# Order of VectorE, GpSimd and SyncE in a vision tower with attention and routed experts: turn of the centred tokens, sum with beta

**Profiler page.** The page is one execution under the profiler, slowest core; times in us unless marked ns, Lnnn a source line. Parts: engine busy times, 40 slices in busy tenths (PEclk is TensorE's granted clock), DMA queues, the critical chain, the costliest instruction groups (busy, mean ns, idle before and its releaser), DMA issues.

```text
span 582.3 us, 10934 instructions
## 1 busy us (share of the span) xinstructions
PE 553.1 (95%) x3020; PEld 271.9 (47%) x3020; DVE 474.9 (82%) x1427; ACT 289.3 (50%) x856; POOL 390.8 (67%) x393
## 2 busy tenths in 40 slices
PE   6889999999999999999999999999999999999995
PEld 5765254444535444453544445354454534444353
DVE  4988989797988979798897979879797996858463
ACT  2575343636555363654536365463536545364461
POOL 1449567693948759394875939588493957859571
PEclk9999999999999999999999999999999998999999
DMA  6100240614326061432605144250524316050301
GB/s 203 38 2 0 52 118 10 127 52 99 87 50 137 8 133 47 95 92 45 143 6 123 58 85 104 38 148 4 113 71 89 81 29 140 2 97 34 64 34 37
DMA packets 113326, 42.15 MB, mean 72 GB/s; under 512 B 100977, under 2 KB 101618, under 8 KB 113138
## 3 DMA queue, kind: packets, MB, share of 16 engines
q1 hardware_dynamic: 112802, 41.14, 30.9%
q10 hardware_dynamic: 432, 0.32, 0.2%
q0 software_dynamic: 32, 0.00, 0.0%
HBM read 25.24 MB, written 16.19 MB: 71 GB/s over the span
## 4 chain that ended last, share of the span: by engine, by line
PE 55%; DVE 21%; ACT 12%; issue 7%; POOL 4%; DMA 1%; POOLq 0%; DVEq 0%; ACTq 0%
PE ps L1266 37%; ACT xn L615 6%; PE py L1279 5%; ACT yn L654 4%; DVE topi L890 3%; PE ps L1224 3%; DVE halves L851 2%; DVE gap L884 2%; PE ps L1198 2%; PE ps L1147 2%; DVE hc L787 2%; DVE top L878 2%; DVE ss L799 2%; DVE ht L915 2%; DVE stats L859 1%
## 5 line engine op out<-in xcount | busy, mean ns | idle before, releaser
L508 POOL TENSOR_TENSOR hg<-rl,gt 128x512 f32<-128x512 f32 x192 | 237.4, 1276 | 14.2 <-ACT rl L664 14.1
L944 DVE SCALAR_TENSOR_TENSOR hg<-ps,nb,gt 128x512 f32<-128x512 f32 x320 | 220.8, 744 | 8.9 <-PE ps L1266 2.2
L1266 PE MATMUL ps<-xs,w1f 64*128 64x512 f32 x1024 | 227.0, 596 | 0.2 <-ACT rl L664 0.2
L1279 PE MATMUL py<-hg,w2s 128*64 128x512 f32 x960 | 211.9, 594 | 0.0
L664 ACT ACTIVATE rl<-ps,b1s 128x512 f32<-128x512 f32 x192 | 131.7, 687 | 106.1 <-PE ps L1266 105.4
L1266 PEld LDWEIGHTS ps<-xs,w1f 64*128 64x128 f32 x1024 | 106.5, 188 | 110.1 <-issue 103.2
L1279 PEld LDWEIGHTS py<-hg,w2s 128*64 128x64 f32 x960 | 67.6, 137 | 130.1 <-issue 128.5
L640 ACT ACTIVATE sq<-yc 128x64 f32<-128x64 f32 x120 | 28.9, 242 | 93.0 <-DVE yc L983 93.0
L491 POOL TENSOR_TENSOR yg<-yn,vectors_sb 128x512 f32<-128x512 f32 x15 | 19.0, 1267 | 68.5 <-ACT yn L654 68.5
L479 POOL TENSOR_TENSOR shift<-nmean,rstd 128x8 f32<-128x8 f32 x16 | 3.3, 204 | 63.4 <-DVE rstd L865 63.4
L615 ACT ACTIVATE xn<-h,shift,rstd 128x64 f32<-128x64 f32 x128 | 44.2, 427 | 1.5 <-POOL shift L479 1.5
(11 more groups left out here) (120 smaller groups left out, 591.1 us busy)
## 6 DMA issues: line engine op xcount, KB each, us to landing
gt<-gates_turned SPq DMA_DIRECT2D x120, 64.0 KB, 2.3
xin<-in_patches SPq DMA_DIRECT2D x16, 256.0 KB, 3.8
y_mem<-y SPq DMA_DIRECT2D x60, 64.0 KB, 2.2
f<-y_mem SPq DMA_DIRECT2D x15, 256.0 KB, 3.4
out<-res SPq DMA_DIRECT2D x15, 256.0 KB, 3.7
x_mem<-x SPq DMA_DIRECT2D x56, 64.0 KB, 2.5
xs<-x_mem SPq DMA_DIRECT2D x14, 256.0 KB, 2.9
tokens_mem<-ht SPq DMA_DIRECT2D x52, 64.0 KB, 2.2
```

Source lines behind the costliest of these rows:

```text
L508: nc.gpsimd.tensor_tensor(hg[g % GRING][:, :], rl[n % RRING][:, :], gt[par][:, tile_of(q)], ALU.mult).then_inc(gated_pool, 1)
L944: nc.vector.scalar_tensor_tensor(hg[g % GRING][:, :], ps[bank_of(g)][:, :], nb1[:, c:c + 1], gt[par][:, tile_of(q)], ALU.max, ALU.mult).th ...
L1266: nc.tensor.matmul(ps[bank_of(g)][:, :], w1f[rows, c * P:(c + 1) * P], xs[par][rows, :], start=True, stop=True).then_inc(s_done, 1)
L1279: last = nc.tensor.matmul(py[tile * C:(tile + 1) * C, :], w2s[:, c * C:(c + 1) * C], hg[(g + tile) % GRING][:, :], start=c == 0, stop=c == ...
```

**Starting point.**

| what | value |
|---|---|
| time, median of 3 (lowest to highest) | 583.12 us (582.68 to 584.27) |
| the profiled execution: its own time, its span | 584.13 us, 582.3 us |
| granted TensorE clock, mean | 0.996 |
| TensorE matmuls (PE) busy | 553.1 us, 95% of the span |
| VectorE (DVE) busy | 474.9 us, 82% |
| GpSimd (POOL) busy | 390.8 us, 67% |
| ScalarE (ACT) busy | 289.3 us, 50% |
| one step in the middle (logits to logits, 260.93 to 295.07 us) | 34.14 us |

**Task.**

```python
h = einsum('bnk,ek->bne', patches, W) + b + pos_embed
# attention on the normalised tokens (x = _layernorm(h)), 8 heads of 8 channels
k = _ln(qkv, kln_weight, kln_bias, headc)   # centred and scaled within each head
v = _ln(qkv, vln_weight, vln_bias, headc)
kv = einsum('bhnd,bhne->bhde', k, v) / N
h = h + einsum('bhnd,bhde->bhne', qkv, kv) + x
# experts on x = _layernorm(h)
topk_vals, topk_idx = top_k(x @ gate_w + gate_b, 2)
hid = relu(einsum('bsh,ehf->bsef', x, w1) + b1)
expert_out = einsum('bsef,efh->bseh', hid, w2) + b2
moe = sum(softmax(topk_vals) * expert_out[topk_idx])
y = x + moe
h = h + _layernorm(y) * gamma + beta
```

**Change tried.** On VectorE `turn_tokens_32`, the 32x32 transpose of the centred tokens of image s+3, moves from behind `center_heads` to behind `normalise_heads`. On GpSimd `add_beta`, which adds beta to the second residual stream of image s+2, moves from the end of the step to directly behind `center_tokens`. On SyncE the tokens' way to memory moves behind the gates' way back, and the tokens' way back moves behind the starts of the x and y transfers.

```diff
@@ SyncE @@
                 if has(s + 1):
                     gates_to_memory(s + 1)
-                if has(s + 3):
-                    tokens_to_memory(s + 3)
                 if has(s + 1):
                     gates_from_memory(s + 1, 1 - par)
                 if has(s + 3):
-                    tokens_from_memory(s + 3)
+                    tokens_to_memory(s + 3)
                 if has(s + 2):
                     x_to_memory(s + 2)
                 if has(s + 1):
                     y_to_memory(s)
+                if has(s + 3):
+                    tokens_from_memory(s + 3)
                 if has(s + 2):
                     x_from_memory(s + 2, par)
@@ GpSimd @@
                 if has(s + 3):
                     center_tokens(s + 3)
                 if has(s + 2):
+                    add_beta(s + 2)
                     shift_again(s + 2)
                 if has(s - 1):
                     times_gamma(s - 1)
                     add_residual(s - 1)
-                if has(s + 2):
-                    add_beta(s + 2)
@@ VectorE @@
                 if has(s + 3):
                     center_heads(s + 3)
-                    turn_tokens_32(s + 3)
                 if has(s + 2):
                     statistics(s + 2, 0)
                     statistics(s + 2, 1)
@@
                     normalise_heads(s + 3)
+                    turn_tokens_32(s + 3)
                 if has(s + 2):
                     turn_x_32(s + 2)
```

**Outcome.** Faster: a run takes 1.5% less time than it did.

| | before | after |
|---|---|---|
| time, median (lowest to highest) | 583.69 us (582.68 to 584.31), 4 runs | 574.54 us (574.21 to 574.86), 4 runs |
| the profiled execution: its own time, its span | 584.13 us, 582.3 us | 574.86 us, 573.1 us |
| granted TensorE clock, mean | 0.996 | 0.997 |

The ratio is 0.9845, with a 95% interval of 0.9827 to 0.9863: about 9 us less.

A forecast was written before the change was run, and what follows sets the result against it. TensorE was taken to bound the kernel, with one hole behind the Gram matmuls; 12 to 13 steps at 0.58 us, 7.0 to 7.5 us, lead from 583.1 to a predicted 576.0 us, range 573.5 to 580.5.

The forecast's parts named there:

- 0.70 us transpose of the centred tokens: VectorE, ahead of statistics and sums of squares: moving it lets ScalarE's copy of the Gram matrix start up to 0.70 us earlier.
- the end of the Gram matmuls caps the gain: TensorE, middle step: the copy cannot start before these matmuls end, leaving about 0.3 us of hole; gain about 0.58 us.
- 12 to 13 steps at 0.58 us, 7.0 to 7.5 us: TensorE's hole behind the Gram matmuls: the whole summed gain, from 583.1 to about 576 us.
- may bring the next norms forward a little more: GpSimd: the 1.33 us sum with beta leaves the start of weighing; small unsized gain, capped by the Gram matmuls.
- have many microseconds to spare: Token transfers behind the later transpose: their data are wanted only by the next attention, so no cost was expected.
- The strongest way to the other side: VectorE's head-mean subtraction waits another 1.33 us, ScalarE ends 0.63 us later, about 591 us; chance of slower 0.09.

**Why the prediction was right, and what it left out.**

The main cause: TensorE is busy in all of a step except for a hole behind the Gram matmuls, where it waits for ScalarE's copy of the Gram matrix. The change made that copy ready when the Gram matmuls end, so the hole shrank from about 0.96 to 0.31 us in eleven steps, 11.4 to 4.1 us over the whole kernel, and the time went from 583.69 to 574.54 us.

- That the 0.70 us transpose of the centred tokens stood in the way of the statistics, and through them of ScalarE's copy, was right: with the late transpose alone the wait for the copy was 0.31 us in every step. The transpose landed where VectorE had waited 1.09 us for the normalised tokens; it now waits 0.47 us there. With only the sum with beta moved it was 0.61 us in a middle step.
- That the end of the Gram matmuls caps the gain and leaves a hole of about 0.3 us was right: 0.31 us. The term of the sum was "12 to 13 steps at 0.58 us, 7.0 to 7.5 us"; the waits fell by 7.3 us. The steps were not alike (0.31 and 0.57 us in the first two, 0.94 to 0.97 in the others), so the gain was 0, 0.26 and eleven times about 0.65 us; the mean served.
- What the sum lacked, in the profiled executions, is a term of 1.7 us; the predicted 576 us were 1.5 us too many. In the last step with a Gram matrix the kernel before had two holes close together, 0.96 and 0.31 us, and behind them the granted clock was 0.62 from 484.6 to 488 us: the hidden layer there took 15.70 us instead of 14.00. With the smaller hole it took 14.00 us. With the transpose moved in this step alone the layer was also back at 14.00 us, and the time fell by 0.9 to 2.3 us, where the hole alone gives 0.56. That the holes brought the clock down is not shown: with the whole change except SyncE's order, which stayed as before, it fell behind stops of 1.63 to 2.65 us inside four hidden layers, and not behind stops of 2.40 and 2.51 us in two others. It is also open in how many of the timed executions of the kernel before it fell. The row of the granted clock on the page before has one digit under 9, in the slice from 480 to 495 us; the prediction did not look there.
- The prediction gave the sum with beta a small part: it "may bring the next norms forward a little more", capped by the Gram matmuls. This was mis-sized. Moved alone, the sum brought the time to 577.90 us, and the wait for the copy from 11.4 to 7.5 us. With the late transpose and the sum left at the end of GpSimd's step the kernel took 578.88 us, only 0.9905 of before, although the wait for the copy was down to 4.1 us. ScalarE's earlier end lets GpSimd start the end of its step earlier, 1.77 us ahead of the hidden layer instead of 1.47, so that the sum with beta came 0.07 us ahead of VectorE's addition of the identity instead of 0.24 us behind it. The addition took 1.34 us, where it took 0.44 before and 0.29 with the whole change; weighing began 2.13 us behind the start of the hidden layer instead of 1.16, and eleven layers took 0.34 or 0.35 us longer, 3.8 us in all. With that sum cut to 8 columns, in the same place, the addition took 0.32 us, the layers 14.00 us, and the ratio was 0.9851, against 0.9845 of the whole change. So the late transpose gives its whole gain only where that sum is out of the addition's way. The prediction did not see this; its sum came out because the change moves the sum with beta as well, and to that extent it was lucky.
- That the later transfers "have many microseconds to spare" was right only with SyncE's new order. With the old one and everything else changed the kernel took 621.65 us: the gates were fetched behind the later tokens, and TensorE's matmuls waited 23.8 us for weighings. The prediction did not price this.
- The strongest way to the other side was that GpSimd's sum with beta, put directly behind the centring, is let in ahead of VectorE's waiting subtraction of the head means. It did not happen: the subtraction took 1.27 us before and after, and the sum grew from 1.33 to 1.73 us. The instruction that was already waiting went first.

The rows agree with a rule of the Trainium skill (the page "SBUF — State Buffer", section "Who interferes with whom"): a VectorE instruction with two inputs in SBUF contends with a GpSimd instruction that reads SBUF, because the port pair that the two engines share is an exclusive lock, and the order in which they issue decides which of them stands still. Here the addition of the identity has both inputs in SBUF and took 1.34 us behind the start of a sum with beta, 0.29 without one.

**What to carry to other kernels.**

Find the step's hole on the busiest engine, and follow back which engine's program order makes the awaited result late; an instruction whose result is wanted much later can then move out of that order, and the gain ends where the next cause takes over. When engines move forward by different amounts, look at which instructions of VectorE and GpSimd now meet: here a lead of 0.07 us made an instruction of 0.29 us last 1.34. A fixed queue order such as SyncE's has to move with the instruction that feeds it, or an urgent transfer waits behind the late one.

**What the runs showed of the hardware.**

- Between two GpSimd instructions back to back, a VectorE instruction with two SBUF inputs that was waiting was let in: the sum with beta took 1.73 us instead of 1.33 while the subtraction kept its 1.27 us.
- Two holes of 0.96 and 0.31 us, with one small product of 0.33 us between them, were followed by a granted clock of 0.62 (484.6 to 488 us) and a layer of 15.70 us, while single holes of 0.94 to 0.97 us in ten other steps were followed by 14.00 us layers. In five other profiles the first hole at that place was 0.60, 0.40 or 0.31 us, the second 0.31 us, and the layer took 14.00 us. With the whole change except SyncE's order, which stayed as before, the granted clock fell to 0.57 to 0.67 behind stops of 1.63, 1.95, 2.34 and 2.65 us inside a layer, and did not fall behind nine others, 2.40 and 2.51 us among them. So the two holes may have made the clock fall in the kernel before, but the length of a hole alone does not settle it.
